# Low parts first, rstd at once, additions and key weights' split later: VectorE's order between a mixture-of-experts layer and attention

## The diff under test

At the end of the first layer, VectorE takes the three low parts of the kept results ahead of the additions of pairs 0 and 1. In the loop over groups of two tiles, the own results are added and the statistics taken as before; the first group then adds pair 2 only and goes straight to its rstd. The additions of the next group's pairs follow the rstd (in the first group: of pair 3), and the units of DVE_BEFORE precede them. The split of the key weights moves from the first group's rstd to behind the second's. The split of the value weights moves from the head of the fourth group to just before its rstd. Nothing is computed otherwise.

```diff
-    DVE_BEFORE = [[], [], tiles(2, 3) + [("Q", 0)], [("Q", 1), ("K", 0, 0)]]
+    DVE_BEFORE = [[], tiles(0, 1), tiles(2, 3) + [("Q", 0)], [("Q", 1), ("K", 0, 0)]]
...
                 if e == OWN:
                     mark_own(2)
+                    for b in blocks.plain[0][i - 2:i + 1]:
+                        own_low(b)
                     for t in range(PER):
                         combine(0, t)
-                    for b in blocks.plain[0][i - 2:i + 1]:
-                        own_low(b)
...
             for n in range(TT // PER):
+                first = n * PER
+                for t in range(first, first + PER):
+                    add_own(t)
+                dve.wait_ge(x_added, first + PER)
+                variance(slice(first, first + PER))
+                if n == 0:
+                    combine(0, PER)
+                for u in DVE_BEFORE[n]:
+                    unit(u)
                 if n == 3:
                     split_gu(V_ITEM)
-                for t in range(n * PER, (n + 1) * PER):
-                    add_own(t)
-                dve.wait_ge(x_added, (n + 1) * PER)
-                variance(slice(n * PER, (n + 1) * PER))
-                if n == 0:
+                rstd(slice(first, first + PER))
+                if n == 1:
                     split_gu(K_ITEM)
-                if n + 1 < TT // PER:
-                    for t in range((n + 1) * PER, (n + 2) * PER):
-                        combine(0, t)
-                if n == 1:
-                    for u in tiles(0, 1):
-                        unit(u)
-                for u in DVE_BEFORE[n]:
-                    unit(u)
-                rstd(slice(n * PER, (n + 1) * PER))
+                for t in range(first + PER + (n == 0), min(first + 2 * PER, TT)):
+                    combine(0, t)
                 for u in DVE_AFTER[n]:
                     unit(u)
```

## The program it belongs to

```python
def ffn(x):                     # 8 experts, top 2, hidden 352
    probs = softmax(x @ router_w.T); vals, idx = top_k(probs, 2)
    vals = vals / vals.sum(-1)
    return sum_e combine[:, e] * (silu(x @ gate_e.T) * (x @ up_e.T)) @ down_e.T
def attn(x):                    # 16 heads of 32, sequence 1024, blocks of 128 keys
    q, k, v = split(x @ w_qkv.T); return blockwise_softmax_attention(q, k, v) @ w_out.T + b_out
x = x + 0.5 * ffn(layernorm(x))
x = x + attn(layernorm(x))
x = x + 0.5 * ffn(layernorm(x))
```

## The kernel as it stood

| what | value |
|---|---|
| median of 3 runs | 493.34 us |
| profiled execution, time / span of the slowest core (core 4) | 492.43 / 490.2 us |
| busy: PE, DVE, ACT | 411.8 (84%), 331.8 (68%), 225.3 (46%) us |
| chain that ended last: PE, DVE | 52%, 28% |
| add_own of tiles 0 and 1, start (core 4) | 193.72, 196.87 us |
| first normalization (ScalarE), start | 205.87 us |
| first tile's low part (VectorE), start | 212.01 us |
| span of cores 0 to 7 | 486.2, 486.5, 486.8, 483.2, 490.2, 483.7, 484.1, 490.1 us |

### One profiled run, no edit

The page is one execution under the profiler, slowest core; times in us unless marked ns, Lnnn a source line. Parts: engine busy times, 40 slices in busy tenths (PEclk is TensorE's granted clock), DMA queues, the critical chain, the costliest instruction groups (busy, mean ns, idle before and its releaser), DMA issues.

```text
span 490.2 us, 7784 instructions; the slowest of 8 cores (483.2 to 490.2 us)
## 1 busy us (share of the span) xinstructions
PE 411.8 (84%) x2831; PEld 322.8 (66%) x2831; DVE 331.8 (68%) x742; ACT 225.3 (46%) x366; POOL 123.9 (25%) x132
## 2 busy tenths in 40 slices
PE   4726989999998797989899997988877966798984
PEld 3415888898897694567687654645444656787872
DVE  3885765765573465987364276695959754699977
ACT  1715355565555353125315435336267141687750
POOL 0013234334434100000010033142435400445310
PEclk9855999999999997579899999999999866899999
DMA  7976175886787064261347105017303314479832
GB/s 210 321 197 187 50 178 161 233 239 154 204 236 260 27 200 171 81 128 50 80 113 198 34 1 129 3 22 225 133 1 110 126 43 141 112 251 322 283 127 85
DMA packets 21427, 71.40 MB, mean 146 GB/s; under 512 B 4301, under 2 KB 6861, under 8 KB 18818
## 3 DMA queue, kind: packets, MB, share of 16 engines
q1 hardware_dynamic: 17170, 59.10, 40.7%
q0 software_dynamic: 4208, 11.68, 8.1%
HBM read 53.91 MB, written 9.44 MB: 129 GB/s over the span
## 4 chain that ended last, share of the span: by engine, by line
PE 52%; DVE 28%; issue 7%; ACT 5%; DMA 3%; POOL 1%; another core or an unknown queue 1%; SPq 0%; DVEq 0%; POOLq 0%; ACTq 0%
PE ps L1797 26%; PE ps L1960 5%; DVE gu_lo L1213 5%; PE ps L2164 3%; PE ps L2136 3%; DVE block_max L1665 2%; PE ps L2191 2%; DMA rows<-h_rows,token_row 2%; PE ps L1808 2%; PE ps L1891 2%; DVE dn_lo L1232 2%; PE ps L2237 2%; DMA x_sb<-x 1%; PE ps L2176 1%; DVE stats L1239 1%
## 5 line engine op out<-in xcount | busy, mean ns | idle before, releaser
L1213 DVE TENSOR_TENSOR gu_lo<-gu_raw,gu_hi 128x704 fp32r<-128x704 f32 (+1 forms) x69 | 64.9, 966 | 31.9 <-ACT gu_hi L902 24.4
L902 ACT ACTIVATE gu_hi<-gu_raw 128x704 fp32r<-128x704 f32 (+1 forms) x76 | 55.6, 760 | 13.2 <-PE ps L2237 10.9
L773 POOL DMA_INDIRECT rows<-h_rows,token_row x31 | 33.8, 1089 | 106.9 <-DVE result_row L1353 98.4
L1175 ACT ACTIVATE pair<-ps 128x1024 f32<-128x1024 f32 x32 | 32.7, 1025 | 33.3 <-PE ps L2176 33.0
L883 POOL TENSOR_TENSOR x_sb<-x_sb,block_weight 128x256 f32<-128x256 f32 x28 | 22.5, 804 | 95.9 <-DVE block_weight L1708 95.1
L1665 DVE TENSOR_REDUCE block_max<-ps 128x4 f32<-128x512 f32 x64 | 41.8, 686 | 6.1 <-PE ps L2136 5.6
L1797 PE MATMUL ps<-rowsT_hi,gu_hi 128*128 128x288 f32 (+1 forms) x192 | 36.2, 312 | 3.2 <-issue 1.7
L783 POOL DMA_INDIRECT y_rows<-y_sb,result_row x20 | 21.7, 1084 | 59.1 <-ACT y_sb L996 56.7
L1960 PE MATMUL ps<-dn_hi,actsT 128*128 128x512 f32 (+3 forms) x102 | 35.8, 408 | 0.0
L1797 PE MATMUL ps<-rowsT_lo,gu_hi 128*128 128x288 f32 (+1 forms) x192 | 34.4, 301 | 0.5 <-issue 0.5
L1797 PE MATMUL ps<-rowsT_hi,gu_lo 128*128 128x288 f32 (+1 forms) x192 | 34.2, 301 | 0.0
(11 more groups left out here) (201 smaller groups left out, 906.2 us busy)
## 6 DMA issues: line engine op xcount, KB each, us to landing
gu_raw<-w_gu SPq DMA_DIRECT2D x16, 1408.0 KB
dn_raw<-w_dn SPq DMA_DIRECT2D x16, 768.0 KB
pair<-y_rows SPq DMA_DIRECT2D x10, 512.0 KB, 4.4
gu_raw<-w_attn SPq DMA_DIRECT2D x3, 1024.0 KB
kst<-kT_hi SPq DMA_DIRECT2D x24, 128.0 KB, 2.4
x_sb<-x SPq DMA_DIRECT2D x4, 512.0 KB, 7.9
h_rows<-h_sb SPq DMA_DIRECT2D x6, 256.0 KB, 6.3
kst<-kT_lo SPq DMA_DIRECT2D x12, 128.0 KB, 2.4
```

The source lines that it names most:

```text
L773: nc.gpsimd.indirect_dma_start(out=rows[0:rows_of_block, slot, :], out_offset=None, in_=h_rows, in_offset=bass.IndirectOffsetOnAxis(ap=tok ...
L902: nc.scalar.activation(gu_hi[:, j % 2, cols], gu_raw[place][:, cols], ACT.Copy).then_inc(gu_hi_done, 1)
L1175: nc.scalar.activation(probsT[:, step % 2, :, :].rearrange("p h q -> p (h q)"), ps[:, banks, :].rearrange("p b q -> p (b q)"), ACT.Exp, sc ...
L1213: v.tensor_tensor(gu_lo[:, j % 2, cols], gu_raw[raw_place(j)[0]][:, cols], gu_hi[:, j % 2, cols].bitcast(F32), ALU.subtract).then_inc(gu_l ...
```

## On the chip

Change in run time: +0.76%.

The changed kernel takes 498.25 us in the median against 493.34 us before (19 executions each); the ratio of the two is 1.0076, with a 95% interval of 1.0052 to 1.0100 (executions disturbed by a lower clock on one die are left out of the ratio, not of the medians). It is slower by 0.76%, which is 3.7 us of 493.34. The profiled execution took 495.81 us; its slowest core is core 2, with 493.6 us.

A forecast was written before the change was run, and what follows sets the result against it. The prediction had TensorE and VectorE taking turns where the change acts, VectorE becoming the limit if the clock held. It gave no full term-by-term sum: likeliest a gain of 3.5 us, 489.8 us, range 486.0 to 495.5.

The forecast's parts named there:

- Low parts first: Ahead of the own-row products: low parts directly follow ScalarE, so TensorE starts about 1.6 us earlier, after some 1.5 us idle.
- The first rstd is ready some 5.6 us earlier: First group: key weights' split (2.49 us) and one pair's addition (1.6 us) leave the stretch ahead of the first rstd.
- pays for the moved work later: VectorE, after waiting some 4 us for the first transposes, does the moved work later; no size given.
- two cases: After TensorE's shorter idle time ahead of the own rows: clock stays at 1.00, about 6 in 10, or falls as before.
- The clock stays at 1.00: Own rows: six tiles take some 11 us, not 19; VectorE becomes the limit; stream some 4 us earlier; about 6 in 10.
- If the clock falls: Own rows at the lower clock as before: net cost 1 to 3 us; value product at 233.7, kernel 496 us.
- the late value split: Value weights' split (2.50 us) behind the last tiles' additions, statistics and two drains delays the first value product; 2.16 us free.
- the cold TensorE: At the first value product, starting at 233.7: TensorE found at a fallen clock; no separate size given.

## Looking back

### Why the prediction was wrong

**The main cause of the measured loss.** The change put work that waits for TensorE (the low parts of transposed tiles) ahead of work that is ready (the additions of pairs) in VectorE's list, and put the value weights' split behind the last tiles. On every core VectorE idles 3.5 to 4.4 us ahead of the first tile's low part, where it had no wait before. The additions that it could have done there come later: in the mean of the cores the last pair's transfer is issued 4.0 us later and its addition starts 5.0 us later. The first value product then begins 3.4 us later, on a TensorE whose clock has meanwhile fallen to 0.50, so that it takes 5.1 us and not 3.0. The changed kernel stands at 1.0076 of the one before. With the additions of pairs 4 to 7 put back it stood at 0.9968, with the value weights' split put back at 1.0010, with both at 0.9915. So the two placements cost 1.61% together, and the rest of the change gains 0.85%.

The Trainium skill, page "PSUM — Partial Sum Buffer", section "Engine vs sequencer instructions", says that VectorE's queue is strictly first in, first out. By that rule an instruction that waits holds up all behind it; the trace agrees, with 4.41 us of idle time while the pairs' additions stood behind.

**Low parts first let TensorE start 1.6 us earlier, after 1.5 us of idle time.** Right: the idle time was 1.50 us on the cores, against 3.20 us in the mean before. Alone, this part took the kernel to 490.88 us, 0.9943 of the time before.

**The first rstd is ready some 5.6 us earlier, but TensorE is still at the own rows; VectorE waits some 4 us for the first transposes and pays for the moved work later.** The wait was right, and the rstd nearly so: counted from the end of the last expert's products, it ended at 18.3 us on core 4 before and at 12.2 us on core 2 after, and the wait is 4.41 us. The consequence is the first step that failed: "pays for the moved work later" stands in the prediction with no time, in neither of its two cases. The runs put a price on it. The late additions of pairs cost 1.08 points of ratio with the value split late and 0.95 with it early, 4.7 to 5.3 us of 493.34 and more than the whole measured loss of 3.7 us. By the medians this is the larger of the two costs; the intervals leave it open.

**The clock stays at 1.00 through the shorter idle time, at 6 in 10, and the stream then begins some 4 us earlier.** This is the second step that failed, and from it the prediction took the sign of its forecast. On none of the changed kernel's eight cores did the clock last through the own rows (16.9 to 18.3 us, where the two cores that kept it needed 10.7); among the seven kernels with 1.50 us of idle time it lasted on 2 of 56 cores. The gain priced for this case was too large as well. Where the clock lasted, TensorE was done with the own rows some 7 us sooner and then waited for VectorE and ScalarE: 2.79 and 4.73 us in the kernel with the low parts alone first, 6.87 us at once in the one with both placements put back. The stream of that core began 1.4 us earlier than the mean of the other seven in the one, 0.4 us in the other (43.6 against 44.0), a tenth to a third of the 4 us. The changed order itself was never seen with the clock kept. But the fallen clock is not what made the loss: the kernel before ran its own rows at 0.50 too, and with both placements put back the kernel gained 0.85%, 4.2 us, with the clock down on seven of eight cores. That is more than the 3.5 us of the forecast, without the clock that the forecast counted on.

**If the clock falls, the late value split costs 1 to 3 us net.** Right in sign. The split's own price was 0.66 points with the pairs late and 0.53 with them early, 2.6 to 3.3 us. As the total of the case, 1 to 3 us were short of the measured 3.7, since the late additions had no term in it and the start of the value product at the lower clock (TensorE had been idle for 8.40 us on core 2) added 2.0 us in the mean; the prediction names the cold TensorE but gives no figure for it. The prediction had that case at 496 us, with the value product at 233.7 us on a cold TensorE. The traces had it at 233.93 on core 2, an agreement that is partly luck, since the last expert's products end 1.7 us earlier on core 2 than on core 4, from which the number was taken; and the ratio gives 497.1 us.

The stated range was also at odds with the prediction's own odds: its upper end of 495.5 us left out the 496 us of a case held at 4 in 10. The forecast of 489.8 us rested on the other case. One reading was off without bearing on the sum: the stream began at 236.73 us on core 4 before; 237.1 is the end of the transposes ahead of it.

The cores spread as well: their streams start between 49.4 and 54.3 us, where they started between 47.8 and 49.3. The last pair bears on this, though it was waited for before too (0.80 to 1.76 us on seven cores): in the changed kernel the two cores that waited 0.14 us or less started first (49.4 and 49.6 us), and the one that waited 3.10 us started last (54.3). That this wait makes the spread was not tried alone.

### What to carry to other kernels

On an engine that works its list in order, put ready work ahead of each instruction that waits for another engine, and ask whether an earlier result will meet a busy user. With the low parts alone first, the first rstd ended 15.0 to 16.2 us after the last expert's products on the seven cores with the clock down; in the changed kernel it ended at 10.8 to 12.2 us; yet TensorE came to the first transposes at 19.0 and 18.9 us in the mean. Take a change of order apart before it is dropped: here one part gained 0.57% alone, and two others turned the whole into a loss. Give each consequence that a forecast names a time of its own: the one left without a price was larger than the measured loss. Forecast a clock from what the same kind of stretch did in the trace (all eight cores had it at 0.50 for nearly all of the own rows), not from the length of the gap ahead of it alone.

### What the runs showed of the hardware

TensorE's clock fell after only 1.50 us of idle time, and not at once: on core 2 the first two own-row products came 0.32 us apart and those behind them 0.43 us, and on core 3 of the same execution the stretch of 188 to 191 us still had a granted clock of 0.91. It then stayed at 0.50 for some 17 us. In that time the products' rows show no idle time, but the weight loads (PEld) ahead of two of every six products each came after a pause of 0.65 us, so that six products took 3.15 us and not six times 0.43. Rows of core 2:

```profile
189.81 0.28 PEld L2190 LDWEIGHTS ps<-gu_hi,is_row 32*128 32x128 f32 x1 [0.65 <-issue]
...
190.95 0.29 PEld L2190 LDWEIGHTS ps<-gu_hi,is_row 128*128 128x128 f32 x1 [0.65 <-issue]
```

The value products of the same kernel, which have no such pauses, began at 0.50 too and had 0.94 within 8 us (239 to 242 us on core 2):

```profile
239.00:242.00 3.00, 3.00 (x17) 2.47 (x16) 1.29 (x2) 1.58 (x3) 0.00 (x0) 0.94 0.24 55
```

The Trainium skill, page "TensorE: Matmul & The Clock Gate", section "A second HAM failure mode: psum-queue depth-cycling", says that short idle times between groups of matmuls can make the clock go back and forth between its two levels. The traces agree only in part: once the clock had fallen it did not go back and forth but stayed low through the own rows with their pauses, on all eight cores before and in 54 of 56 stretches with the low parts first. On the two cores that kept the clock the same two weight loads of every six came after pauses of 0.36 us. Whether the pauses keep the clock low was not tried.
